# The first attention group's row maxima inside the projection of a gated cross-attention and feed-forward block

## The diff under test

The 26 units and the one turn of the first group (`PREPARE`) are issued between the products of projection chunks 4 to 7, at the places of `PLACES`, into one PSUM buffer `peak` of two banks, and the ring of product banks has four banks in place of six. So that the first group's stacks can be loaded at chunk 4, the pieces of the feed-forward weights come two a chunk in chunks 0 to 3. The loops over chunks are unrolled, group 1's stacks are loaded before the projection ends, the weight maximum across partitions is made at the projection's end, and the output bias is added in eight small pieces within attention groups 3 to 10.

```diff
+MU = GH * S // P
+AHEAD = 26
+PREPARE = [("M", i) for i in range(MU // 2)] + [("X", 0)] + [("M", i) for i in range(MU // 2, AHEAD)]
+FIRST_PREPARING = 4
+PLACES = [(4, 5, 6, 8, 9, 10, 11), (0, 2, 4, 6, 8, 9, 11), (0, 2, 4, 6, 8, 9, 11), (0, 2, 4, 6, 8, 10)]
+def prepared_in(n):
+    if n < FIRST_PREPARING:
+        return {}
+    earlier, places = PLACES[:n - FIRST_PREPARING], PLACES[n - FIRST_PREPARING]
+    return {place: sum(map(len, earlier)) + i for i, place in enumerate(places)}
...
-        RING = 6
+        RING = 4
+        peak = ctx.enter_context(nc.psum_tensor("peak", [P, 2, HALF], F32))
...
+        PIECES = 2
...
-                hold(sp, w_topped, n + 1, sp_passed)
-                sp.dma_start(w_raw[:, s] ..., ffn_piece(d, b, s)).then_inc(w_loaded[s], 16)
+                for i in range(PIECES * n, PIECES * (n + 1)):
+                    if i < 2 * B:
+                        at = i % 2
+                        sp.wait_ge(w_topped, i + 1)
+                        sp.dma_start(w_raw[:, at] ..., ffn_piece(d, i // 2, at)).then_inc(w_loaded[at], 16)
...
+                if n == FIRST_PREPARING:
...
+                    load_stacks(sp, d, k, k.qs0, k.ks0, 0, k.group0_loaded)
...
+            def prepare(at):      # TensorE
+                if at == 0:
+                    pe.wait_ge(k.group0_loaded, 16 * STACK_LOADS)
+                else:
+                    before, j = PREPARE[at - 1]
+                    pe.wait_ge(k.max_done if before == "M" else k.xt_copied, j + 1)
+                kind, i = PREPARE[at]
+                if kind == "M":
+                    row_maximum(nc, k.qs0, k.ks0, peak, i).then_inc(k.max_scored, 1)
+                else:
+                    pe.wait_ge(k.e_ready, i + 1)
+                    turn_maxima(nc, k, peak, i).then_inc(k.x_turned, 1)
...
+                    if 4 + t in places:
+                        prepare(places[4 + t])
                     if t == 0:
                         pe.wait_ge(xn_ready, 4 * (n + 3))
                         turn(n, 0)
...
+            def weight_tops(n):   # VectorE
+                for i in range(PIECES * n, PIECES * (n + 1)):
+                    if i < 2 * B:
+                        dve.wait_ge(w_loaded[i % 2], 16 * (i // 2 + 1))
+                        nc.vector.tensor_reduce(k.w_top[:, i % 2, i // 2:i // 2 + 1], w_raw[:, i % 2], ...)
...
-                    for e in range(4):
-                        keys(e)
-                    for c in range(DC):
-                        low(c)
+                    row_max_of(0)
+                    keys(0)
+                    keys(1)
+                    row_max_of(2)
+                    keys(2)
+                    keys(3)
+                    row_max_of(4)
+                    low(0)
+                    low(1)
+                    row_max_of(5)
+                    low(2)
+                    row_max_of(6)
+                    low(3)
                 if not last:
                     statistics(b + s, 1 - s)
                     normalize(b + s, 1 - s)
+                weight_tops(n)
+                row_max_of(8)
                 for e in range(4):
...
+                    if e < 3:
+                        row_max_of(9 + e)
...
+def row_maximum(nc, q, ks, target, i):
+    h, tile = head_and_tile(i)
+    for j in range(2):
+        for c in range(0, P, DK):
+            last = nc.tensor.matmul(target[c:c + DK, j], q[:, h, tile * P + c:tile * P + c + DK],
+                                    ks[:, h, j * HALF:(j + 1) * HALF], tile_position=(0, c), start=True, stop=True)
+    return last
...
-            pe.wait_ge(k.group0_loaded, 16 * STACK_LOADS)
-            for n, (kind, i) in enumerate(PREPARE):
...
-            out.weight_maximum(nc, pool)
-            for i in range(2):
-                pool.wait_ge(x_loaded[i], 16)
-                add_output_bias(nc, k, i)
```

More of the change, by code:

```diff
@@ L49, with head_and_tile @@
 MAGIC = 12582912.0
-def hold(eng, semaphore, value, passed):
-    eng.wait_ge(semaphore, value)
-    eng.sem_inc(passed, 1)
+MU = GH * S // P
[8 more added lines that the diff above has]
+    return {place: sum(map(len, earlier)) + i for i, place in enumerate(places)}
+def head_and_tile(i):
+    half, i = divmod(i, MU // 2)
+    h, q = divmod(i, S // P // 2)
+    return h, half * S // P // 2 + q
 def keep_warm(nc, target, weights, values, count):
@@ L109, in stage_project @@
         projected, evacuated = sem("projected"), sem("evacuated")
-        sp_passed, dve_passed, pool_passed = sem("sp_passed"), sem("dve_passed"), sem("pool_passed")
         km_ready, k_hi, k_lo, q_hi, q_lo = sem("k_kept_ready"), sem("k_hi_ready"), sem("k_lo_ready"), sem("q_hi_ready"), sem("q_lo_ready")
-        stored, group_loaded = k.parts_stored, k.group0_loaded
+        stored = k.parts_stored
+        last_k_stored, w_max_ready = sem("last_k_stored"), sem("w_max_ready")
         w_in = [sem(f"weight_loaded{i}") for i in range(4)]
@@ L119, in stage_project, with chunks @@
         block = ctx.enter_context(nc.Block())
[L121 to L128, removed]
+        def chunks(chunk):
+            for n in range(1, 2 * B):
+                chunk(n // 2, n % 2, n == 2 * B - 1)
         OUT = 12
         STORES = 8
-        k.all_parts = 16 * STORES * (B + 1)
+        PIECES = 2
+        assert PIECES * FIRST_PREPARING == 2 * B
+        k.all_parts = [16 * STORES * (B + 1), 16 * STORES * (B + 1) - 32]
         @block.sync
@@ L139, in load @@
                 if not first:
-                    hold(sp, cl_ready, n + 1, sp_passed)
+                    sp.wait_ge(cl_ready, n + 1)
                     sp.dma_start(c_in[:, s], d["ctxT"][b].rearrange("(c p) t -> p c t", p=P)[:, :, s * HALF:(s + 1) * HALF]).then_inc(c_loaded[s], 16)
-                    hold(sp, xn_ready, 4 * (n + 1), sp_passed)
+                    sp.wait_ge(xn_ready, 4 * (n + 1))
                     sp.dma_start(x_in[:, s], d["x"][b].rearrange("(h t p) e -> h p t e", h=2, p=P)[s]).then_inc(x_loaded[s], 16)
-                hold(sp, keep_ready, n + 1, sp_passed)
+                sp.wait_ge(keep_ready, n + 1)
                 sp.dma_start(m_in[:, s], d["mask"].rearrange("(b o) t -> b o t", o=1)[b][:, s * HALF:(s + 1) * HALF].to_broadcast([P, HALF])).then_inc(m_loaded[s], 16)
-                hold(sp, w_topped, n + 1, sp_passed)
-                sp.dma_start(w_raw[:, s] if s == 0 else w_raw[:, s].rearrange("p (c e) -> p c e", e=D), ffn_piece(d, b, s)).then_inc(w_loaded[s], 16)
+                for i in range(PIECES * n, PIECES * (n + 1)):
+                    if i < 2 * B:
+                        at = i % 2
+                        sp.wait_ge(w_topped, i + 1)
+                        sp.dma_start(w_raw[:, at] if at == 0 else w_raw[:, at].rearrange("p (c e) -> p c e", e=D), ffn_piece(d, i // 2, at)).then_inc(w_loaded[at], 16)
             def store(b, s, last=False):
@@ L152, in store @@
                 groups = lambda name: d[name].rearrange("(b g) p t -> b p g t", g=GH)[b]
-                hold(sp, k_lo, 4 * (n + 2), sp_passed)
-                sp.dma_start(groups("KH")[:, :, cols], kh[:, s]).then_inc(stored[s], 16)
-                sp.dma_start(groups("KL")[:, :, cols], kl[:, s]).then_inc(stored[s], 16)
+                sp.wait_ge(k_lo, 4 * (n + 2))
+                sp.dma_start(groups("KH")[:, :, cols], kh[:, s]).then_inc(last_k_stored if last else stored[s], 16)
+                sp.dma_start(groups("KL")[:, :, cols], kl[:, s]).then_inc(last_k_stored if last else stored[s], 16)
+                if last:
+                    sp.wait_ge(stored[0], 16 * STORES * (B + 1))
+                    sp.wait_ge(last_k_stored, 32)
+                    load_stacks(sp, d, k, k.qs1, k.ks1, 1, k.group1_loaded)
                 if not last:
-                    hold(sp, evacuated, OUT * (n + 1) + 8, sp_passed)
+                    sp.wait_ge(evacuated, OUT * (n + 1) + 8)
                     for t in range(4):
@@ L160, in store @@
                                      vf[:, s, t].rearrange("p (g e) -> p g e", g=GH)).then_inc(stored[s], 16)
-                hold(sp, q_lo, 4 * (n + 2), sp_passed)
+                sp.wait_ge(q_lo, 4 * (n + 2))
                 sp.dma_start(groups("QH")[:, :, cols], qh[:, s]).then_inc(stored[s], 16)
@@ L172, in _ @@
             load(0, 0, first=True)
[L173 to L186, removed]
+            for n in range(1, 2 * B):
+                load(n // 2, n % 2)
+                store((n - 1) // 2, (n - 1) % 2)
+                if n == FIRST_PREPARING:
+                    for s in range(2):
+                        sp.wait_ge(stored[s], 16 * STORES * 2)
+                    sp.wait_ge(w_topped, 2 + 2 * B)
+                    sp.wait_ge(rows_out, 16 * 3 * B)
+                    sp.wait_ge(fill_done, 1)
+                    load_stacks(sp, d, k, k.qs0, k.ks0, 0, k.group0_loaded)
+            sp.wait_ge(k.xt_copied, 1)
+            for h in range(GH):
```

(171 more changed lines are left out.)

18 lines of the change are left out of this document (4 added, 14 removed).

## The program it belongs to

```python
def block(x, ctx, mask, g_xattn, g_ffn):
    x = x + tanh(g_xattn) * xattn(layernorm(x), ctx, mask)   # softmax(QK^T / sqrt(32)) V, then Wo, bo
    x = x + tanh(g_ffn) * ffn(layernorm(x))                  # quantized W1, gelu, quantized W2
    return x
# xattn: scores are -1e9 where mask == 0; ffn: weights and activations rounded to 8-bit grids,
# the weight's scale from max(abs(W)) over the whole matrix
```

## Baseline

| what | before |
|---|---|
| median of 3 runs (1498.84 to 1502.08) | 1502.02 us |
| the profiled execution, its own time | 1498.04 us |
| the profiled execution, its span | 1496.2 us |
| granted TensorE clock, mean over the span | 0.994 |
| PE, DVE, ACT, POOL busy, share of the span | 96%, 84%, 61%, 60% |

### Profiler output for the unedited kernel

How to read it: one execution, slowest core, us unless ns; L and a number is a source line. 1 busy time by engine, 2 the same in 40 slices (tenths; PEclk the granted TensorE clock), 3 DMA queues, 4 the chain that set the end, 5 groups by cost and what they waited for, 6 DMA issues and landing times. The chain is left out here.

```text
span 1496.2 us, 34622 instructions
## 1 busy us (share of the span) xinstructions
PE 1429.0 (96%) x14753; PEld 591.1 (40%) x14753; DVE 1260.6 (84%) x1305; ACT 905.4 (61%) x1068; POOL 904.9 (60%) x696
## 2 busy tenths in 40 slices
PE   7999999879999999999999999999989989998998
PEld 3444444323333333333333333333334434443443
DVE  6877777588898989898989899999937789999896
ACT  4332323236767777777777777777777778772554
POOL 7421111058888888888888888888894649930010
PEclk9999999999999999999999999999999999999999
DMA  9665555660353033303330332130026716551982
GB/s 310 204 218 191 175 194 185 186 169 20 79 149 82 21 86 86 84 22 90 86 76 30 90 87 68 38 89 16 20 75 242 271 57 276 231 197 45 360 326 85
DMA packets 123662, 198.74 MB, mean 133 GB/s; under 512 B 11764, under 2 KB 65012, under 8 KB 121984
## 3 DMA queue, kind: packets, MB, share of 16 engines
q1 hardware_dynamic: 114240, 178.30, 38.7%
q10 hardware_dynamic: 5856, 9.44, 1.9%
q0 software_dynamic: 3424, 8.95, 1.8%
HBM read 120.10 MB, written 68.16 MB: 126 GB/s over the span
## 5 line engine op out<-in xcount | busy, mean ns | idle before, releaser
L778 POOL TENSOR_TENSOR x<-x 128x512 f32<-128x512 f32 x512 | 662.0, 1307 | 138.3 <-ACT x L832 134.3
L867 DVE TENSOR_REDUCE row_max<-ring 128x1 f32<-128x1024 f32 x512 | 610.2, 1215 | 79.7 <-PE ring L677 76.6
L832 ACT ACTIVATE x<-ring 128x1024 f32<-128x1024 f32 x512 | 513.9, 1024 | 227.3 <-PE ring L739 225.7
L701 PE MATMUL o_acc<-x,v 128*32 128x512 f32 x2048 | 264.5, 592 | 3.2 <-ACT x L832 2.3
L739 PE MATMUL ring<-ffn_w_int 128*32 128x512 f16 x2560 | 194.4, 380 | 2.2
L677 PE MATMUL ring<-ffn_w_int 128*32 128x512 f16 x2560 | 194.1, 379 | 0.5
L710 PE MATMUL sum_acc<-x,ones 128*32 128x512 f32 x1024 | 132.3, 592 | 1.4 <-POOL x L778 1.4
L677 PE MATMUL ring<-x 128*32 128x512 f16 x1536 | 119.1, 391 | 12.3 <-DVE row_max L867 8.0
L1303 PE MATMUL hid<-ffn_space,ffn_w_int 128*128 128x512 bf16 x512 | 115.7, 379 | 11.1 <-ACT ffn_space L1335 9.4
L739 PEld LDWEIGHTS ring<-ffn_w_int 128*32 128x32 f16 x2560 | 62.8, 96 | 152.5 <-DVE row_max L867 77.7
L739 PE MATMUL ring<-x 128*32 128x512 f16 x1536 | 115.7, 380 | 2.8 <-DVE row_max L867 1.1
(11 more groups left out here) (216 smaller groups left out, 2133.8 us busy)
## 6 DMA issues: line engine op xcount, KB each, us to landing
scratch_G<-gelu_kept SPq DMA_DIRECT2D x48, 512.0 KB, 2.6
gelu_kept<-scratch_G SPq DMA_DIRECT2D x16, 1024.0 KB, 5.9
x<-in_ctxT SPq DMA_DIRECT2D x8, 1024.0 KB, 7.3
x<-in_x SPq DMA_DIRECT2D x8, 1024.0 KB, 9.1
v<-scratch_V SPq DMA_DIRECT2D x16, 512.0 KB, 8.0
ffn_space<-scratch_G SPq DMA_DIRECT2D x8, 1024.0 KB, 6.9
scratch_V<-x SPq DMA_DIRECT2D x28, 256.0 KB, 3.2
out<-x POOLq DMA_DIRECT2D x7, 1024.0 KB, 5.2
```

What stands on the lines that cost most here:

```text
L701: last = nc.tensor.matmul(oacc[h * DK:(h + 1) * DK], v[buf][:, kt, h * DK:(h + 1) * DK], prob[:, s % 2, h, part], tile_position=(0, h * DK ...
L778: nc.gpsimd.tensor_tensor(pair[:, s % 2, h], prob[:, s % 2, h, 0], prob[:, s % 2, h, 1], ALU.add).then_inc(pair_done, 1)
L832: nc.scalar.activation(prob[:, s % 2, h], ring[slot][:], ACT.Exp, scale=SM_SCALE).then_inc(exp_done, 1)
L867: nc.vector.tensor_reduce(mraw[:, i:i + 1], ring[slot][:], AX.XY, ALU.max).then_inc(max_done, 1)
```

## A guess before measuring

TensorE was taken to set the projection's pace, VectorE that between the stages. 30 us off the path, less 13 for units, 4 for VectorE's order and 4 for early weight pieces, gave 9 off 1502: 1493 us, range 1485 to 1500.

## Measured

Change in run time: +0.36%.

| what | before | after |
|---|---|---|
| median (12 runs each) | 1498.82 us | 1504.55 us |
| range | 1497.11 to 1502.08 | 1500.94 to 1508.10 |
| ratio, after to before | | 1.0036, 95% interval 1.0026 to 1.0047 |
| profiled execution, time / span | 1498.04 / 1496.2 us | 1504.07 / 1501.9 us |
| first scores of attention start at | 319.54 us | 323.70 us |

The change made the kernel slower by 5.7 us, or 0.36%. The first scores, which the change should have brought forward, start 4.2 us later.

What follows compares the result with a forecast made beforehand.

Steps and rivals of the forecast that it cites:

- The 30.2 us between the stages come off the path: Between projection and first scores, TensorE's maxima wait on VectorE's reductions; the change was to remove this stretch, 289.33 to 319.54 us.
- Two things eat into the gain: Of 17 us left, VectorE's fixed order in chunks 4 to 7 takes 4 us, extra weight pieces in chunks 0 to 3 another 4.
- The units, 13 us: In projection chunks 4 to 7, 26 units and one turn added to a gapless TensorE cost 0.45 to 0.6 us each.
- let the unit overlap the next product: In TensorE's dense stream a unit's tail overlaps the next product, so it costs 0.45 to 0.6 us, not 0.61 alone.
- One `peak` buffer makes the unit behind a chunk's tenth product wait, 4 us in all: In chunks 4 to 7, VectorE's statistics and normalization precede the maximum at place 8; place 9's unit waits 1 to 2 us.
- The second weight piece in each early chunk, 4 us: In chunks 0 to 3, extra pieces meet a busy VectorE at 55 to 70 us: two of 2.28 us, 4 us counted.
- The way to a slower kernel: Late lows and four-bank ring cost 4 us in each of the last four chunks, 5 in the first two: 1506 us.

## Review

### Why the prediction was wrong

It forecast 1493 us and a gain of 9 us; the change cost 5.7 us. The main cause: the first unit of maxima stands in chunk 4 of the projection and needs the first group's stacks (its Q and K parts, loaded back from memory), and their load is issued too late. TensorE, which had not waited longer than 0.5 us in these chunks before, stood for 9.99 us until the last transfer landed, and then worked at a lower granted clock (0.84 on average from 175 to 190 us, where 1.00 is 2.4 GHz). With the loads issued about 6 us earlier, ahead of the Q stores of chunk 3, and nothing else altered, the wait was gone and the kernel took 1493.31 us in place of 1504.55: 11.2 us less, or 13.0 us when each is set against the kernel before as timed beside it, and 0.45% faster than the kernel before. That single order decides whether the change gains or loses.

Point by point:

- **The 30.2 us between the stages come off the path: right.** From the projection's end to the first scores it was 33.9 us before (285.66 to 319.54) and is 3.8 us after.
- **Two things eat into the gain: wrong, and here the prediction failed.** Its sum 30 - 13 - 4 - 4 had a term for TensorE's units, one for VectorE's order and one for the early chunks, and none for the arrival of the data that the units read. Between the stages that load had been hidden behind the projection's last products; moved to chunk 4 it came to stand in the chain weight pieces, Q parts, Q stores, loads, first unit. The missing term was 13.1 us: 10.0 of wait, and 3.1 of low clock that was gone too when the loads came earlier (chunk 4 took 48.97 us against 37.51 then, chunk 5 took 41.62 against 39.94).
- **The units, 13 us: too small.** A unit takes 0.64 us between two products, not 0.45 to 0.6; the 26 take 16.7 us. Issuing each unit's matmuls twice cost another 9.8 to 11.7 us, so this is TensorE's own time and little hides it. The step that failed was to let the unit overlap the next product: 0.43 us of it are its matmuls, and some 0.2 us come on top at the two changes of tile shape. The Trainium skill says, on the page "TensorEngine Tiling (Array Packing)", in "Key Properties", that a change of tiling mode drains the engine. The 0.2 us agree with it, but no run sets a drain apart from other costs of the change.
- **One `peak` buffer makes the unit behind a chunk's tenth product wait, 4 us in all: wrong, and near in size by luck.** No unit waited for the buffer. The turns of `x` waited instead for the lows (the low float16 parts that VectorE makes of each turn), 2.24 and 1.31 us in chunks 5 and 6. With the loads early and two units moved from chunk 4 to chunk 5, two units did wait for the buffer, 3.1 us.
- **The second weight piece in each early chunk, 4 us: 0.95 us at the start of chunk 4.** VectorE did get 14.62 of 15 us to do from 55 to 70 us, and the ring of four banks held TensorE up for 3.7 us behind chunk 0. But the kernel before lost 4.4 us of its own in waits on the lows up to there, which the changed kernel largely did not. With four banks alone, the kernel before was no slower (ratio 0.9986, 0.9976 to 0.9995).
- **The way to a slower kernel was named wrongly.** It put 16 us on late lows and the ring in the last four chunks and 5 in the first two, for 1506 us. The lows took 3.6 us in the last four, and the first four ended 0.95 us late; that 1504.55 us lies near 1506 is luck.

The books of chunks 4 to 7: they grew by 33.3 us, and 0.9 us of waits on the lows that they had before went. Of these 34.2 us, 16.7 are the units, 10.0 the wait for the stacks, 3.6 the waits on the lows and 3.1 the stretches at the low clock; some 0.8 are left for the turn of the maxima, which was not measured apart. Without the late load, the terms that were too small and too large nearly cancel: the kernel with the earlier loads gained 7.3 us on the kernel before, where 9 were forecast. That vouches for the sum's total, not for its terms. That its time is the forecast 1493 us is luck besides, since the forecast counted from 1502 us, the median of three runs, and the kernel before had 1498.82 and 1500.63 in the longer series.

From the first scores (4.2 us late) to the end the lag grows to 5.7 us. Some 0.9 us of that is there within the first group, which starts at a clock below 1.00 after the change (0.93 and 0.95 from 310 to 340 us); the rest was not traced further. It is not in the main the late load: with the earlier loads the way from the first scores to the end is also 1.1 us longer than before, against 1.5 us. The other parts of the change (unrolled loops, the earlier load of group 1, the bias in pieces) were not varied one by one.

### What to carry to other kernels

When work is moved earlier, follow its inputs as well as its engine: find the instruction that issues its load, the order of that queue, and what the entry ahead of it waits for. A load that is free where it stands can become the longest wait where it is moved to, and issuing it as soon as its destination is free, ahead of stores that nobody waits for, may be the whole difference. Here work put into a full engine cost nearly its full price, with the switch of shape on both sides; the price is read between two neighbours in a dense stream, not from the work's own length.

### What was not expected of the hardware

- Small tiles between full products cost more than their matmuls: 0.64 us a unit, of which its eight matmuls account for 0.43 us.
- A wait of 2.24 us on the lows was followed by a lower granted clock in the changed kernel (0.89 from 220 to 235 us), and not in the kernel with earlier loads, where the same wait of 2.24 us (to 212.48 us) left 1.00 in the stretches around it. Chunk 5, with this wait in it, took 1.7 us longer in the first. Why the clock fell in one and not in the other was not tested.
- Eleven loads were issued in 5.7 us in one kernel and 7.8 us in the other, by the same code some 6 us apart; what slowed them was not tested.
